# A vision tower on one core: ScalarE restores the attention penalty, and five other moves

## The chip, the cores and the metric

The kernel runs on one core of a Trainium2 chip. The metric is the device time of one execution in microseconds (us). The kernel before was timed in three runs, the changed kernel in the same way; medians are compared.

## The reference

32 images of 64 x 64 x 3 are cut into 16 patches each, 512 tokens in all, and go through an embedding and two attention blocks. All arithmetic is fp32. Cut to what matters:

```python
h = patches @ W + b + pos_emb                      # 512 tokens x 192
a = softmax(q @ k.T / 4) @ v                       # 12 heads of 16; within segments (images)
h = layernorm(h + a @ Wo.T + bo)
probs = softmax(h @ Wg.T + bg)                     # 8 experts, the two best are kept
hw = (h @ A + ba) * combine                        # rank 16 per expert
qkv = h @ Wqkv.T + bqkv + 2 * (hw @ Bm + combine @ bb)
h = layernorm(h + softmax(q @ k.T / 4) @ v @ Wproj.T + bproj)
```

In both attentions every token sees the 16 tokens of its own image and no others.

## The kernel before

The 512 tokens are four tiles of 128. Each tile goes through two units, one per attention block: units 0 to 3 are the first block of the four tiles, units 4 to 7 ("gated", because they hold the choice of experts) the second. The code writes each engine's order out by hand; engines meet by semaphores alone, and each engine runs its own list strictly in order.

**Start.** SP and ACT load the pixels and the embedding weights in six slices `xw[:, c]` (L172 on SP: slices 0, 2, 4; L254 to L256 on ACT: 1, 3, 5). PE runs 37 idle products (WARM, L468), then 24 embedding products (L472), slice by slice, four tiles in each.

**A unit on PE.** Its steps are, by the helpers' names and the lines of their products: `turn_h` (L485) turns h; ACT copies the result to hT (`turned_h`, L266). `first_keys` (L513) makes keys, which DVE spreads to kxa (L337). `queries_keys` (L524) makes, in two calls, the rest of keys and queries; ACT copies them (L274, L277, L280), and POOL spreads the remaining keys to kxb (L229). `other_images` (L566, L567) puts -1e30 in the PSUM tile of the scores, S, wherever query and key are of different images; pairs of images share a 32-row block. `scores` (L575, L577, L582) adds the products of queries and keys on top. `values` (L538) makes v, which ACT copies to vy in four parts (L290). DVE reduces S to its largest value (top, L342), subtracts (sc, L344), ACT takes exponentials (prob, L296), DVE transposes (probT, L349), `context` (L600) multiplies with vy, DVE divides (rden L354, cx L356) and transposes (cxT, L362), `output` (L611) projects. DVE adds h (y, L369), takes moments (st L385, mv L387), and POOL normalizes (veps L235, rstd L237, h L242).

**The gate.** For units 4 to 7 PE also runs `gate` (L549) into PSUM bank G. DVE finds the two best experts (t L397, lg L399, rep L401, zap L404, chosen L407), ACT takes the exponentials (L301), DVE makes comb and hw (grec L413, comb L416, hw L419), PE turns both (`turn_gated`, L556 and L557), and ACT copies them (L306, L307) for the following `first_keys`.

**The order.** An iteration t on PE finishes unit t's scores and starts unit t + 1 (L632 to L647):

```python
turn_h(t + 1); queries_keys(t, BC); [gate(t + 1)]; queries_keys(t, QC)
other_images(t); context(t - 1); values(t); [turn_gated(t + 1)]
scores(t); first_keys(t + 1); output(t - 1)
```

ACT (L312 to L323): values(t-1), exps(t-1), turned_h(t+1), keys(t), [gate_exps], queries(t), [turned_gated]. DVE (L434 to L448): residual(t-2), [two_greatest], moments(t-2), [weighted], context(t-1), turned_context(t-1), softmax_shift(t) (top and sc), spread_keys(t+1), turned_probs(t). POOL (L245 to L248): spread_keys(t), normed(t-2). Brackets stand for t + 1 of 4 or more. Two waits matter below: `first_keys(u)` waits for the division cx of unit u - 2, whose PSUM bank it writes, and `turn_h(u)` of a gated unit waits for POOL's normalization of the same tile.

Of the kernel before, what the change touches and what calls it, by code (L numbers as in the profile page):

```python
# [32 lines left out]
EPS = 1e-5  # L33
WARM = 37
NEG = -3.0e38
# [21 lines left out]
ALLC = 2 * WC + ER + EXPERTS  # L57
XW = TOKENS + D


# [5 lines left out]
def tower(nc, xw_d, posb_d, w1_d, w2_d, gw_d, lb_d, bias_d, bb_d, out_d):  # L66
    with ExitStack() as ctx:
# [6 lines left out]
        def sem(name):  # L74
# [17 lines left out]
        image = sb("image", [ROWS + 2, P], BF16)  # L92
        other = sb("other", [ROWS + 2, 2 * GW], BF16)
        minus_half = sb("minus_half", [P, 1])

# [22 lines left out]
        rep = sb("rep", [P, TILES, 8])  # L118
        zap = sb("zap", [P, TILES, 2 * EXPERTS])
        chosen = sb("chosen", [P, TILES, EXPERTS])  # L120
        ge = sb("ge", [P, TILES, EXPERTS])
# [6 lines left out]
        S = bank("ps_s", 2)  # L128
        QK, V, CX, Y, T, G = [bank("ps_" + n) for n in ("qk", "v", "cx", "y", "t", "g")]
        scores_ps = S[:, S0:S0 + KEYS].rearrange("p (b k) -> p b k", b=HEADS)  # L130
        ctx_ps = CX[0:HALF, 0:CC * CS * CXW].rearrange("p (b d) -> p b d", d=HD1)

        xw_in = [sem(f"xw_in{c}") for c in range(FC)]
        posb_in, w1qk_in, w1vo_in, w2_in, gw_in, lb_in, bias_in, bb_in = [
            sem(n) for n in ("posb_in", "w1qk_in", "w1vo_in", "w2_in", "gw_in", "lb_in", "bias_in", "bb_in")]
# [13 lines left out]
        kxb_ok, veps_ok, rstd_ok, norm_ok = [sem(n) for n in ("kxb_ok", "veps_ok", "rstd_ok", "norm_ok")]  # L149
        bc_ps, last_vy_ok, last_ok, out_done = [sem(n) for n in ("bc_ps", "last_vy_ok", "last_ok", "out_done")]  # L150

# [17 lines left out]
        @block.sync  # L169
        def _(sp):  # L170
            for c in range(0, FC, 2):
                sp.dma_start(xw[:, c], xw_d[c]).then_inc(xw_in[c], 16)  # L172
            sp.dma_start(w1[0:HALF, :, 0:VC], w1_d[:, :, 0:VC]).then_inc(w1qk_in, 16)
            sp.dma_start(weights[ONE:ONE + 1, 1, :], bias_d).then_inc(bias_in, 16)
            sp.dma_start(w1[0:HALF, :, VC:WC], w1_d[:, :, VC:WC]).then_inc(w1vo_in, 16)
            sp.dma_start(gw[0:HALF], gw_d).then_inc(gw_in, 16)
            sp.dma_start(weights[HALF:HALF + EXPERTS, 0, WC:WC + OC], bb_d).then_inc(bb_in, 16)
            sp.dma_start(lb[:], lb_d).then_inc(lb_in, 16)
            sp.dma_start(w2[0:HALF], w2_d).then_inc(w2_in, 16)
            for g in range(TILES):  # L180
# [71 lines left out]
        @block.scalar  # L252
        def _(act):
            act.dma_start(xw[:, 1], xw_d[1]).then_inc(xw_in[1], 16)  # L254
            act.dma_start(xw[:, 3], xw_d[3]).then_inc(xw_in[3], 16)
# [38 lines left out]
            def exps(u):  # L294
                act.wait_ge(sub_ok, u + 1)
                act.activation(prob[:, u], sc[:, u], ACT.Exp, scale=ATT_SCALE).then_inc(p_ok, 1)  # L296

            def gate_exps(u):
                g = u - TILES
                act.wait_ge(lg_ok, g + 1)  # L300
                act.activation(ge[:, g], lg[:, g, 0:EXPERTS], ACT.Exp, accum_out=gsum[:, g]).then_inc(ge_ok, 1)  # L301
# [7 lines left out]

            constants()  # L310
            turned_h(0)
            for t in range(UNITS):  # L312
                if t >= 1:
                    values(t - 1)
                    exps(t - 1)
                if t + 1 < UNITS:
                    turned_h(t + 1)
                keys(t)
                if gated(t + 1):
                    gate_exps(t + 1)  # L320
                queries(t)
                if gated(t + 1):
                    turned_gated(t + 1)  # L323
# [4 lines left out]
        def _(dve):  # L328
# [65 lines left out]
            def two_greatest(u):  # L394
                g = u - TILES
                dve.wait_ge(g_ps, g + 1)
                dve.max(t8[:, g], G[:, ER:ER + EXPERTS]).then_inc(t8_ok, 1)  # L397
                dve.wait_ge(t8_ok, g + 1)
                dve.tensor_scalar(lg[:, g, 0:EXPERTS], G[:, ER:ER + EXPERTS], t8[:, g, 0:1], None,  # L399
                                  ALU.subtract).then_inc(lg_ok, 1)  # L400
                dve.tensor_scalar(rep[:, g, 0:2], t8[:, g, 0:2], t8[:, g, 0:1], None, ALU.subtract).then_inc(rep_ok, 1)  # L401
                dve.wait_ge(lg_ok, g + 1)
                dve.wait_ge(rep_ok, g + 1)
                dve.match_replace(out=zap[:, g], in_to_replace=rep[:, g], in_values=lg[:, g],  # L404
                                  imm_value=TAKEN).then_inc(zap_ok, 1)
                dve.wait_ge(zap_ok, g + 1)
                dve.tensor_tensor(chosen[:, g], zap[:, g, 0:EXPERTS], lg[:, g, 0:EXPERTS],  # L407
                                  ALU.not_equal).then_inc(chosen_ok, 1)

            def weighted(u):  # L410
                g = u - TILES
                dve.wait_ge(ge_ok, g + 1)
                dve.reciprocal(grec[:, g], gsum[:, g]).then_inc(grec_ok, 1)  # L413
                dve.wait_ge(grec_ok, g + 1)
                dve.wait_ge(chosen_ok, g + 1)
                dve.scalar_tensor_tensor(out=comb[:, g], in0=ge[:, g], scalar=grec[:, g], in1=chosen[:, g],  # L416
                                         op0=ALU.mult, op1=ALU.mult).then_inc(comb_ok, 1)
# [9 lines left out]
            dve.memset(rep[:], NEG).then_inc(pads_ok, 1)  # L427
            dve.memset(zap[:], NEG).then_inc(pads_ok, 1)
            for g in range(TILES):
                embedded(g)  # L430
            dve.wait_ge(head_ok, 3)
            dve.wait_ge(pads_ok, 3)
            spread_keys(0)
            for t in range(LAST):  # L434
                if t >= 2:
                    residual(t - 2)
                if gated(t + 1):
# [9 lines left out]
                spread_keys(t + 1)  # L447
                turned_probs(t)  # L448
            residual(LAST - 2)
            moments(LAST - 2)  # L450
# [14 lines left out]
        def _(pe):  # L465
# [4 lines left out]
            def embed(c, g):  # L470
                pe.wait_ge(xw_in[c], 16)
                last = pe.matmul(embedding_bank(g)[:, 0:D], xw[:, c, g * P:(g + 1) * P], xw[:, c, TOKENS:XW],  # L472
                                 start=(c == 0), stop=(c == FC - 1))
# [84 lines left out]

            def other_images(u):
                if u == 0:  # L560
                    pe.wait_ge(const_ok, 1)
                else:
                    pe.wait_ge(sub_ok, u)
# [3 lines left out]
                pe.matmul(S[:, 512:512 + GW], image[ROWS:ROWS + 2], other[ROWS:ROWS + 2, 0:GW], start=True, stop=False,  # L567
                          skip_group_check=True)

            def scores(u):  # L570
                pe.wait_ge(q_ok, u + 1)
                pe.wait_ge(kxa_ok, u + 1)
                for m in range(PAIRS):
                    r = slice(32 * m, 32 * m + 32)
# [48 lines left out]
            for c in range(FC - 1):  # L623
                for g in range(TILES):
                    embed(c, g)
            for g in range(TILES - 1):
                embed(FC - 1, g)
            pe.wait_ge(ident_ok, 1)
            turn_h(0)
            embed(FC - 1, TILES - 1)  # L630
            first_keys(0)
            for t in range(LAST):  # L632
                turn_h(t + 1)
                queries_keys(t, BC)
                if gated(t + 1):
                    gate(t + 1)
                queries_keys(t, QC)
                other_images(t)
                if t >= 1:
                    context(t - 1)  # L640
                values(t)
                if gated(t + 1):
                    turn_gated(t + 1)
                scores(t)
                first_keys(t + 1)
                if t >= 1:
# [57 lines left out]
```

## Time and profile before

| what | us |
|---|---|
| median of three runs (71.03 to 71.39) | 71.17 |
| the profiled execution's own time | 71.45 |
| its span | 69.2 |
| busy PE, PE's weight loads | 60.9, 52.1 |
| busy DVE, ACT, POOL | 45.1, 27.6, 26.4 |

The span runs from the first to the last recorded instruction; some 2.2 us of the profiled execution's time lie around it. PE is busy 88% of the span, but its products overlap in the records, so the busy time says how seldom it waits, not how fast it works. Steps of PE are better measured by the chain of waits, which gives each step the time by which it moves the end.

### The profile page before, as it was taken

To read this page: it belongs to the slowest core of one execution; us is meant where nothing else is said; L and a number is where in the kernel's file an instruction comes from. 1 tells how busy PE (TensorE), PEld (TensorE's weight loads), DVE (VectorE), ACT (ScalarE), POOL (GpSimd) and SP (SyncE) were. 2 spreads that over 40 slices of the span, in tenths; PEclk is the share of its full clock that TensorE was granted. 3 is DMA by queue.
4 is the path that set the end of the run, shared out by engine and by line. 5 is a ranking of instruction groups with operands and counts; after the bars stand their busy time and mean duration, and the time that the engine had idled before them with its cause. 6 is when DMAs were issued, how large, how long until landed. Compare 5 with 4: busy or idle time off the path is not lost.

```text
span 69.2 us, 1891 instructions
## 1 busy us (share of the span) xinstructions
PE 60.9 (88%) x749; PEld 52.1 (75%) x749; DVE 45.1 (65%) x129; ACT 27.6 (40%) x89; POOL 26.4 (38%) x53
## 2 busy tenths in 40 slices
PE   3999999999979999996799969999999999989500
PEld 4999999877757987784499838985998598879400
DVE  3800000541576998969987799689968987896740
ACT  0280000034783765722491519453925484060000
POOL 6995003004114038406800573048206815810440
PEclk9999999999999999999999999999999999999996
DMA  0899999910000000000000000000000010010011
GB/s 0 236 408 413 369 291 310 245 27 0 0 0 0 0 9 0 0 0 0 9 0 0 5 0 5 0 9 0 0 0 0 9 57 0 0 57 9 0 57 57
DMA packets 2586, 4.47 MB, mean 65 GB/s; under 512 B 265, under 2 KB 1481, under 8 KB 2578
## 3 DMA queue, kind: packets, MB, share of 16 engines
q1 hardware_dynamic: 2002, 3.08, 14.8%
q10 hardware_dynamic: 576, 1.28, 5.0%
q8 instruction: 6, 0.10, 0.7%
q14 instruction: 2, 0.02, 0.1%
HBM read 3.96 MB, written 0.39 MB: 63 GB/s over the span
## 4 chain that ended last, share of the span: by engine, by line
PE 64%; DVE 20%; issue 6%; ACT 4%; POOL 1%; POOLq 1%; DVEq 0%
PE ps_qk L524 8%; PE ps_cx L513 7%; PE ps_v L538 7%; PE ps_t L468 6%; PE ps_cx L600 6%; PE ps_y L611 5%; PE ps_qk L472 3%; PE ps_g L549 3%; PE ps_cx L472 3%; PE ps_v L472 3%; DVE sc L344 2%; DVE chosen L407 2%; PE ps_y L472 2%; DVE top L342 2%; DVE probT L349 2%
## 5 line engine op out<-in xcount | busy, mean ns | idle before, releaser
L229 POOL TENSOR_TENSOR kxb<-k,head 64x512 f32<-64x512 f32 x8 | 8.3, 1034 | 28.3 <-ACT k L274 28.3
L290 ACT ACTIVATE vy<-ps_v 32x192 f32<-32x192 f32 x30 | 9.8, 328 | 2.7 <-PE ps_v L538 2.3
L524 PE MATMUL ps_qk<-hT,weights 97*128 97x128 f32 (+2 forms) x60 | 8.6, 274 | 0.0
L524 PEld LDWEIGHTS ps_qk<-hT,weights 97*128 97x128 f32 (+2 forms) x60 | 7.7, 190 | 0.0
L538 PE MATMUL ps_v<-weights,hT 97*128 97x192 f32 (+2 forms) x32 | 7.4, 352 | 0.0
L468 PE MATMUL ps_t<-idle 128*128 128x128 bf16 x65 | 6.0, 271 | 1.0 <-DVE idle L423 1.0
L333 DVE TENSOR_TENSOR h<-ps_qk,pos 128x192 f32<-128x192 f32 x1 | 0.4, 358 | 9.4 <-PE ps_qk L472 9.4
L468 PEld LDWEIGHTS ps_t<-idle 128*128 128x128 bf16 x65 | 5.6, 125 | 1.1 <-DVE idle L423 1.0
L242 POOL TENSOR_SCALAR h<-y,mv,rstd 128x192 f32<-128x192 f32 x6 | 6.2, 1026 | 0.7
L342 DVE TENSOR_REDUCE top<-ps_s 128x12 f32<-128x384 f32 x8 | 4.4, 556 | 2.9 <-PE ps_s L582 2.7
L513 PE MATMUL ps_cx<-hT,weights 97*128 97x128 f32 (+2 forms) x32 | 5.6, 296 | 0.7
L513 PEld LDWEIGHTS ps_cx<-hT,weights 97*128 97x128 f32 (+2 forms) x32 | 4.2, 189 | 2.6 <-issue 2.1
L600 PE MATMUL ps_cx<-vy,probT 128*32 128x68 f32 x192 | 5.4, 226 | 0.7 <-DVE probT L349 0.7
L266 ACT ACTIVATE hT<-ps_t 96x256 f32<-96x256 f32 x6 | 2.3, 379 | 9.1 <-PE ps_t L485 8.9
L337 DVE TENSOR_TENSOR kxa<-ps_cx,head 128x512 f32<-128x512 f32 x8 | 5.5, 682 | 0.6 <-PE ps_cx L513 0.6
L611 PE MATMUL ps_y<-weights,cxT 96*128 96x192 f32 (+1 forms) x28 | 5.8, 329 | 0.0
L296 ACT ACTIVATE prob<-sc 128x384 f32<-128x384 f32 x8 | 4.2, 523 | 4.0 <-DVE sc L344 3.9
L538 PEld LDWEIGHTS ps_v<-weights,hT 97*128 97x128 f32 (+2 forms) x32 | 5.0, 189 | 0.9 <-issue 0.2
L600 PEld LDWEIGHTS ps_cx<-vy,probT 128*32 128x32 f32 x192 | 4.0, 109 | 1.7 <-DVE probT L349 1.0
L349 DVE STREAM_TRANSPOSE probT<-prob 128x384 f32<-128x384 f32 x8 | 4.6, 578 | 0.7 <-ACT prob L296 0.6
L274 ACT ACTIVATE k<-ps_qk 64x128 f32<-64x128 f32 x8 | 2.2, 273 | 7.1 <-PE ps_qk L524 7.0
L237 POOL TENSOR_TENSOR rstd<-veps,minus_half 128x1 f32<-128x1 f32 x8 | 4.5, 568 | 0.7
(102 smaller groups left out, 127.7 us busy)
## 6 DMA issues: line engine op xcount, KB each, us to landing
xw<-in_xw ACTq DMA_DIRECT2D x3, 352.0 KB, 5.8
xw<-in_xw SPq DMA_DIRECT2D x3, 352.0 KB, 5.3
weights<-in_w SPq DMA_DIRECT2D x2, 288.0 KB, 8.1
weights<-in_w SPq DMA_DIRECT2D x1, 576.0 KB, 9.0
out<-h SPq DMA_DIRECT2D x4, 96.0 KB, 1.6
lb<-in_lb SPq DMA_DIRECT2D x1, 288.0 KB, 7.4
posb<-in_posb ACTq DMA_DIRECT2D x1, 192.0 KB, 8.2
weights<-in_gw SPq DMA_DIRECT2D x1, 102.0 KB, 7.7
```

Source lines behind the costliest of these rows:

```text
L229: pool.tensor_tensor(kxb[:, u], k2[:, u].unsqueeze(1).to_broadcast([DB, GROUP, P]), head4[0:DB].unsqueeze(2).to_broadcast([DB, GROUP, P]), ...
L242: pool.tensor_scalar(h[:, u + TILES], y[:, u], mv[:, u, 0:1], rstd[:, u], ALU.subtract, ALU.mult).then_inc(norm_ok, 1)
L290: last = act.activation(vy[32 * m:32 * m + 32, u % 2, :, m, 0:HD], V[32 * m:32 * m + 32, 0:D].rearrange("p (h d) -> p h d", h=HEADS), ACT. ...
L342: dve.tensor_reduce(top[:, u], scores_ps, AX_X, ALU.max).then_inc(top_ok, 1)
L349: dve.transpose(probT[:, u].rearrange("p h q -> p (h q)"), prob[:, u].rearrange("p h k -> p (h k)")).then_inc(pT_ok, 1)
L468: pe.matmul(T[:, 0:P], idle[:], idle[:], start=True, stop=True)
L472: last = pe.matmul(embedding_bank(g)[:, 0:D], xw[:, c, g * P:(g + 1) * P], xw[:, c, TOKENS:XW], start=(c == 0), stop=(c == FC - 1))
L513: last = pe.matmul(CX[:, K1:K1 + P], w[:, KC:KC + P], a, start=(i == 0), stop=(i == len(parts) - 1))
L524: last = pe.matmul(out[:, c:c + P], w[:, c:c + P], a, start=(i == 0), stop=(i == len(parts) - 1))
L538: last = pe.matmul(V[:, 0:D], a, w[:, VC:VC + D], start=(i == 0), stop=(i == len(parts) - 1))
L600: last = pe.matmul(out, probT[:, u, slot(hd)], vy[:, u % 2, hd], start=True, stop=True)
L611: last = pe.matmul(output_bank(u)[:, 0:D], cxT[0:rows, u, c, :], w[0:rows, c, OC:OC + D], start=(c == 0 and u != LAST), stop=(c == 1), ski ...
```

## The change

In words, part by part:

- `WARM` goes from 37 to 31 idle products.
- Slice 0 of the pixels comes as two transfers: SP brings tiles 0 and 1 and the weights, ACT, ahead of its other slices, tiles 2 and 3. The slice's columns are put in another order on the host.
- PE makes the penalty once, ahead of the last slice's embedding. ACT copies it from S to an SBUF tile, `mask`. For units 1 to 7 ACT copies it back from `mask` to S as soon as DVE has subtracted, and `scores` waits for that.
- PE runs `turn_h` two units ahead, between `first_keys` and `output`, and `values` before `context`.
- ACT copies the turned h before it takes the exponentials.
- DVE transposes the probabilities at the head of the next iteration and adds the residual at the end of the iteration, one iteration sooner.
- The gate's `zap` and `chosen` lie in PSUM bank G instead of SBUF.

```diff
-WARM = 37
+WARM = 31
+XA = TOKENS // 2 + D
...
+        mask = sb("mask", [P, HEADS, PAIR])
...
-        zap = sb("zap", [P, TILES, 2 * EXPERTS])
-        chosen = sb("chosen", [P, TILES, EXPERTS])
...
+        zap = G[:, 2 * P:2 * P + 2 * EXPERTS]
+        chosen = G[:, 2 * P + 2 * EXPERTS:2 * P + 3 * EXPERTS]
...
-            for c in range(0, FC, 2):
-                sp.dma_start(xw[:, c], xw_d[c]).then_inc(xw_in[c], 16)
+            sp.dma_start(xw[:, 0, 0:XA], xw_d[0, :, 0:XA]).then_inc(xw_in[0], 16)
+            sp.dma_start(xw[:, 2], xw_d[2]).then_inc(xw_in[2], 16)
+            sp.dma_start(xw[:, 4], xw_d[4]).then_inc(xw_in[4], 16)
...
+            act.dma_start(xw[:, 0, XA:XW], xw_d[0, :, XA:XW]).then_inc(other_x_in, 16)
             act.dma_start(xw[:, 1], xw_d[1]).then_inc(xw_in[1], 16)
...
+            def keep_mask():
+                act.wait_ge(mask_ps, 1)
+                act.activation(mask[:], scores_ps, ACT.Copy).then_inc(mask_ok, 1)
+
+            def other_images(u):
+                act.wait_ge(sub_ok, u)
+                act.wait_ge(mask_ok, 1)
+                act.activation(scores_ps, mask[:], ACT.Copy).then_inc(mask_in, 1)
...
             constants()
+            keep_mask()
             turned_h(0)
             for t in range(UNITS):
                 if t >= 1:
                     values(t - 1)
-                    exps(t - 1)
                 if t + 1 < UNITS:
                     turned_h(t + 1)
+                if t >= 1:
+                    exps(t - 1)
+                    other_images(t)
                 keys(t)
...
-            dve.memset(zap[:], NEG).then_inc(pads_ok, 1)
...
             for t in range(LAST):
-                if t >= 2:
-                    residual(t - 2)
+                if t >= 1:
+                    turned_probs(t - 1)
...
                 spread_keys(t + 1)
-                turned_probs(t)
-            residual(LAST - 2)
+                if t >= 1:
+                    residual(t - 1)
+            turned_probs(LAST - 1)
...
             def scores(u):
...
+                if u == 0:
+                    pe.wait_ge(mask_ok, 1)
+                else:
+                    pe.wait_ge(mask_in, u)
...
+            other_images()
             for g in range(TILES - 1):
                 embed(FC - 1, g)
...
             first_keys(0)
+            turn_h(1)
             for t in range(LAST):
-                turn_h(t + 1)
                 queries_keys(t, BC)
                 if gated(t + 1):
                     gate(t + 1)
                 queries_keys(t, QC)
-                other_images(t)
+                values(t)
                 if t >= 1:
                     context(t - 1)
-                values(t)
                 if gated(t + 1):
                     turn_gated(t + 1)
                 scores(t)
                 first_keys(t + 1)
+                if t + 1 < LAST:
+                    turn_h(t + 2)
                 if t >= 1:
                     output(t - 1)
             queries_keys(LAST, BC)
             queries_keys(LAST, QC)
-            other_images(LAST)
             context(LAST - 1)
```

## Rows read from the trace of the kernel before

**Rows 1.** Stretches between `first_keys`: length, busy PE, PEld, DVE, ACT, POOL, clock, DMA.
```profile
17.96:22.51 4.55, 4.07 (x72) 3.25 (x68) 3.40 (x7) 2.68 (x9) 1.03 (x1) 1.00 0.00 0
22.51:27.18 4.67, 4.67 (x77) 3.88 (x73) 4.19 (x10) 2.92 (x10) 1.72 (x3) 1.00 0.02 4
27.18:34.44 7.26, 6.02 (x82) 4.53 (x79) 6.35 (x20) 3.29 (x13) 3.72 (x6) 1.00 0.00 0
34.44:41.89 7.45, 6.67 (x86) 5.54 (x87) 6.12 (x20) 3.65 (x14) 2.85 (x5) 1.00 0.02 3
41.89:48.55 6.66, 6.51 (x87) 5.55 (x87) 5.70 (x20) 3.65 (x14) 2.67 (x5) 1.00 0.02 4
```
**Rows 2.** The chain that ended last: start us, us that the step held it, what.
```profile
25.81 0.85 PE ps_v L538 x4
...
49.45 0.66 PE ps_y L611 x4
50.11 0.22 PE ps_t L485 x2
50.33 0.67 PE ps_qk L524 x6
51.00 0.53 PE ps_g L549 x4
...
52.20 0.16 PE ps_s L566
52.36 0.66 PE ps_cx L600 x24
```
**Rows 3.** The timeline, iterations 0 and 2: start us, duration, engine, line, what, its wait.
```profile
17.60 0.15 PEld L582 LDWEIGHTS ps_s<-kxb,q 64*32 64x32 f32 x8 [0.30 <-POOL kxb L229]
...
18.69 0.56 DVE L344 TENSOR_TENSOR sc<-ps_s,top 128x384 f32<-128x384 f32 x1
...
25.03 0.27 ACT L274 ACTIVATE k<-ps_qk 64x128 f32<-64x128 f32 x1 [0.29 <-PE ps_qk L524]
...
25.13 0.68 PE L600 MATMUL ps_cx<-vy,probT 128*32 128x68 f32 x24
...
25.38 1.03 POOL L229 TENSOR_TENSOR kxb<-k,head 64x512 f32<-64x512 f32 x1 [3.76 <-ACT k L274]
...
26.15 0.42 DVE L356 TENSOR_TENSOR cx<-ps_cx,rden 96x256 f32<-96x256 f32 x1
...
27.37 1.03 POOL L242 TENSOR_SCALAR h<-y,mv,rstd 128x192 f32<-128x192 f32 x1
```
**Rows 4.** ScalarE's exponentials in the page's table of groups: busy us, mean ns, idle before.
```profile
L296 ACT ACTIVATE prob<-sc 128x384 f32<-128x384 f32 x8 | 4.2, 523 | 4.0 <-DVE sc L344 3.9
```
**Rows 5.** The timeline of the gate, iterations 3 and 5.
```profile
29.46 0.73 PE L549 MATMUL ps_g<-weights,hT 96*128 96x136 f32 x4
...
31.03 1.03 POOL L229 TENSOR_TENSOR kxb<-k,head 64x512 f32<-64x512 f32 x1 [2.63 <-ACT k L274]
...
31.18 0.92 DVE L407 TENSOR_TENSOR chosen<-zap,lg 128x8 f32<-128x8 f32 x1
...
33.27 0.33 PE L556 MATMUL ps_g<-ident,hw 128*128 128x128 f32 x1 [0.97 <-DVE hw L419]
...
45.12 0.23 DVE L399 TENSOR_SCALAR lg<-ps_g,t 128x8 f32<-128x8 f32 x1
...
45.86 0.17 DVE L407 TENSOR_TENSOR chosen<-zap,lg 128x8 f32<-128x8 f32 x1
```
**Rows 6.** The chain from PE's first product on; SP's three pixel transfers, issue to landing.
```profile
1.04 4.13 PE ps_t L468 x37
...
5.91 0.64 PE ps_cx L472 x2
...
6.97 0.33 PE ps_y L472 x2
...
DMA to landing us min/median/max: 4.0/5.3/6.7
```

More of the change, by code:

```diff
@@ L133, in tower @@
         xw_in = [sem(f"xw_in{c}") for c in range(FC)]
+        other_x_in = sem("other_x_in")
         posb_in, w1qk_in, w1vo_in, w2_in, gw_in, lb_in, bias_in, bb_in = [
@@ L149, in tower @@
         kxb_ok, veps_ok, rstd_ok, norm_ok = [sem(n) for n in ("kxb_ok", "veps_ok", "rstd_ok", "norm_ok")]
-        bc_ps, last_vy_ok, last_ok, out_done = [sem(n) for n in ("bc_ps", "last_vy_ok", "last_ok", "out_done")]
+        mask_ps, mask_ok, mask_in, bc_ps, last_vy_ok, last_ok, out_done = [
+            sem(n) for n in ("mask_ps", "mask_ok", "mask_in", "bc_ps", "last_vy_ok", "last_ok", "out_done")]
         def embedding_bank(g):
@@ L403, in two_greatest @@
                 dve.wait_ge(rep_ok, g + 1)
-                dve.match_replace(out=zap[:, g], in_to_replace=rep[:, g], in_values=lg[:, g],
+                dve.match_replace(out=zap, in_to_replace=rep[:, g], in_values=lg[:, g],
                                   imm_value=TAKEN).then_inc(zap_ok, 1)
                 dve.wait_ge(zap_ok, g + 1)
-                dve.tensor_tensor(chosen[:, g], zap[:, g, 0:EXPERTS], lg[:, g, 0:EXPERTS],
+                dve.tensor_tensor(chosen, zap[:, 0:EXPERTS], lg[:, g, 0:EXPERTS],
                                   ALU.not_equal).then_inc(chosen_ok, 1)
@@ L415, in weighted @@
                 dve.wait_ge(chosen_ok, g + 1)
-                dve.scalar_tensor_tensor(out=comb[:, g], in0=ge[:, g], scalar=grec[:, g], in1=chosen[:, g],
+                dve.scalar_tensor_tensor(out=comb[:, g], in0=ge[:, g], scalar=grec[:, g], in1=chosen,
                                          op0=ALU.mult, op1=ALU.mult).then_inc(comb_ok, 1)
@@ L431, in _ @@
             dve.wait_ge(head_ok, 3)
-            dve.wait_ge(pads_ok, 3)
+            dve.wait_ge(pads_ok, 2)
             spread_keys(0)
             for t in range(LAST):
-                if t >= 2:
-                    residual(t - 2)
+                if t >= 1:
+                    turned_probs(t - 1)
                 if gated(t + 1):
@@ L471, in embed @@
                 pe.wait_ge(xw_in[c], 16)
-                last = pe.matmul(embedding_bank(g)[:, 0:D], xw[:, c, g * P:(g + 1) * P], xw[:, c, TOKENS:XW],
+                if c == 0 and g == TILES // 2:
+                    pe.wait_ge(other_x_in, 16)
+                x = g * P if g < TILES // 2 else g * P + D
+                last = pe.matmul(embedding_bank(g)[:, 0:D], xw[:, c, x:x + P], xw[:, c, TOKENS // 2:XA],
                                  start=(c == 0), stop=(c == FC - 1))
@@ L557, in turn_gated, with other_images @@
                 pe.transpose(G[0:EXPERTS, P:2 * P], comb[:, g], ident[:]).then_inc(gT_ps, 1)
[L559 to L563, printed above, removed]
+            def other_images():
+                pe.wait_ge(const_ok, 1)
                 pe.matmul(S[:, S0:S0 + 2 * GW], image[0:2], other[0:2], start=True, stop=False, skip_group_check=True)
                 pe.matmul(S[:, 512:512 + GW], image[ROWS:ROWS + 2], other[ROWS:ROWS + 2, 0:GW], start=True, stop=False,
-                          skip_group_check=True)
+                          skip_group_check=True).then_inc(mask_ps, 1)
             def scores(u):
@@ L671 @@
     x = a["x"].reshape(IMAGES, side, PATCH, side, PATCH, CH).transpose(2, 4, 5, 0, 1, 3).reshape(FC, P, TOKENS)
-    xw = np.concatenate([x, a["L0_tok_W"].reshape(FC, P, D)], 2)
+    xw = np.concatenate([x[..., :TOKENS // 2], a["L0_tok_W"].reshape(FC, P, D), x[..., TOKENS // 2:]], 2)
     posb = np.stack([np.tile(a["L0_tok_pos_emb"], (P // NTOK, 1)), np.broadcast_to(a["L0_tok_b"], (P, D))], 1)
```

## The prediction

> **What bounds the kernel.** I read the chain of waits first: it runs through PE for 64% of the span. So I cut the span at each `first_keys` and read the busy time between the cuts [rows 1]: the reader should compare the length of a stretch with what PE had to do in it. Iteration 2 (4.67 us) and iteration 5 (6.66) have PE busy to the end; there only less work on PE helps. Iteration 1 (4.55) holds 0.48 us of waiting. Iterations 3 and 4 take 7.26 and 7.45, though 4 has the same steps as 5: 0.79 is waiting, and in 3 it is more. The chain gives PE's steps [rows 2]: values 0.85 (four products), output 0.66, turning h 0.22, a call of `queries_keys` 0.67 for six products (0.45 for four), gate 0.53, penalty 0.16, context 0.66. The timeline [rows 3, 5] gives what waits.
>
> I call the start of `first_keys(t)` F(t), and walk from one to the next with the new orders. The walk uses the trace's durations only.
>
> **Start: 0.17 sooner.** 37 idle products hold PE 4.13 us, 0.112 each [rows 6]; six fewer end at 4.50 instead of 5.17. SP's three slices land 4.0, 5.3 and 6.7 us after issues at 0.8, 1.2 and 1.7 [rows 6], so at 4.8, 6.5 and 8.4, some 1.8 us apart while ACT's queue shares the bandwidth. SP's part of slice 0 is now 448 of 704 columns, so I estimate that it lands 0.36 of 1.8 sooner, near 4.15, and ACT's smaller part before it: the pixels are there at 4.50. But PE is at its slow level then: an embedding product pair takes 0.64 early and 0.33 from 6.97 on [rows 6], which are the two levels, 1.2 and 2.4 GHz, though the page's clock row shows full speed throughout; by the durations the rise was near 6.6. If it stays there, the 0.67 us gained are slow ones and are worth half: 0.33. Bounds: 0.67 if the rise comes by 4.5, nothing if it comes as much later as the idle products are fewer. I take 0.33. The penalty's products, 0.16, now stand ahead of the last slice. Net −0.17. The copy to `mask` (ACT) and the extra transfer issue lie in ACT's idle time while pixels are embedded; without that cover each would cost about 0.5.
>
> **Iteration 0: nothing.** The 0.16 of penalty is gone from between queries and values, but `scores` waits for POOL's kxb anyway [rows 3], and kxb hangs on ACT's copy of the keys, which does not move.
>
> **ScalarE's penalty copy** has no row before. Bounds: below it ACT's copy of 64x128 keys (0.27), above it DVE's pass over the same 128x384 scores (0.56) [rows 3]. The nearest row is ACT's own pass over 128x384, 0.52 [rows 4]. I take that, with about 0.02 between operations. The Trainium skill (ScalarE: Activation LUTs, "Step-by-step: what each stage is for") says that ScalarE writes PSUM with less latency than SBUF; no row here shows it, and by it the sum would be a tenth or two lower.
>
> **Iteration 1: 0.33 sooner.** New chain from F(1): DVE finishes sc at 1.29 (18.69 + 0.56, F(1) being 17.96) [rows 3]; ACT, which now copies the turned h first, is free for the exponentials at 1.37, for the penalty at 1.92, for keys at 2.45. From keys to kxb it is 0.35, kxb takes 1.03 [rows 3]: 3.83. The last third of `scores` starts 0.04 later and `first_keys` 0.35 after that (17.60 to 17.96): 4.22 instead of 4.55. PE's own work would allow 3.9, so ACT and POOL bind here. Placing values ahead of context removes the old wait: the probabilities are turned when values are done.
>
> **Iteration 2: 0.08 later.** PE's sum falls to 4.51, but `first_keys(3)` must wait for cx of unit 1. From the start of context to the end of cx are 1.44 us (25.13 to 26.57) [rows 3], with 0.05 for the semaphore 1.49. After context PE has only `scores` to do: 27.18 − 25.13 − 0.85 − 0.60, hence about 0.60, with context 1.26. Values used to fill this gap and now stand ahead. So 4.51 + 0.24 = 4.75. On DVE cx and its transposition now hold back unit 1's top to F(2) + 0.30; sc ends 1.16 later, at 1.46, exponentials begin at 1.49, the penalty at 2.04, keys at 2.58 (qk's products are done at 2.40).
>
> **Iteration 3: 0.45 sooner.** `turn_h(4)` waits for POOL's normalization: kxb starts at F(2) + 2.93, the normalization ends 3.02 after it (25.38 to 28.40) [rows 3], that is 1.20 after F(3); PE is there at 0.64. So it starts at 1.25, then 0.22, output 0.66, 0.45: the gate starts at 2.58. In the trace it starts at 29.46, and `turn_gated` 3.81 later, at 33.27, waiting for hw [rows 5]. What of the 3.81 changes: chosen, with both inputs in SBUF, took 0.92 instead of 0.17 and ended within 0.04 of POOL's kxb (31.03 + 1.03) [rows 5]. With an input in PSUM it should not be held (sc, one input in each, keeps its 0.56 beside POOL's work): −0.75. DVE's first gate operation started 0.77 after the gate's start, whose products had themselves just waited; now the turned probabilities, late because ACT turns h first, let it start at 0.65: −0.12. PSUM itself costs: lg, which reads PSUM, takes 0.23, chosen 0.17 [rows 5], so 0.06 each for chosen and comb: +0.12. That leaves 3.06, and from there to `first_keys` 1.17 as before (33.27 to 34.44). 2.58 + 3.06 + 1.17 = 6.81 instead of 7.26.
>
> **Iteration 4: 0.95 sooner.** POOL ends the normalization 0.3 after F(4) and is in time for `turn_h(5)`; ACT's exponentials are later but with the gate's products in between keys come at F + 3.65, and the penalty copy is done at 2.75: 0.9 of slack. The wait for hw goes: DVE's gate takes 3.81 − 0.75 − 0.77 − 0.06 (semaphore) = 2.23 undisturbed, 2.35 with PSUM's share, while after the gate PE has 0.67 + 1.18 + 0.66 = 2.51 to do (1.18 is values with six products). 6.66 − 0.16 = 6.50 instead of 7.45. Cover gone: a disturbance of DVE over 0.15 would be paid in full.
>
> **Iterations 5 and 6: 0.16 sooner each**, the penalty's products alone. **The rest: about nothing**: unit 7's context could start 0.16 sooner, but residual and turned probabilities on DVE let it start 0.08 sooner, and keys after the penalty copy make kxb late by 0.1.
>
> **Sum.** −0.17 − 0.33 + 0.08 − 0.45 − 0.95 − 0.32 + 0.02 = −2.12. Against the profiled execution's own 71.45 this is 69.33; that execution stands 0.28 over the median, so against the median 69.05, rounded 69.1.
>
> A rule against the change: that PSUM operands cost lg's 0.06 more is measured. The Trainium skill (VectorE: DVE Perf Modes, "The TRN2 errata") makes the fixed part 62 cycles longer from PSUM, an estimate of 0.065; if the output in PSUM paid it as well, the sum would be 0.07 higher in iteration 3, 69.2 in all.
>
> **Rivals.**
> 1. PSUM marks do not free chosen. For it: only one operand moves, lg stays in SBUF. Against: sc above. In iteration 3 of the walk chosen starts 0.2 after kxb's start (31.18 − 31.03 in the trace, 0.15) and ends with it: +0.65; in iteration 4 it starts just before kxb. 69.75.
> 2. ACT and DVE take over from PE: residual now stands ahead of turning the probabilities, and the penalty ahead of keys. About 0.2 in each of iterations 1, 2, 3 and the end: 69.9. For: the ungated stretches have no slack (iteration 2). Against: gated ones have 0.9.
> 3. More gain: the clock rises early, and penalty copies are short: 0.33 + 0.3, 68.4.
> 4. Slower: the penalty copy is long. Place: ACT, between exponentials and keys, with kxb and `scores` behind keys. Each extra microsecond is paid in full in iterations 1, 2 and the end, beyond 0.4 in 3, beyond 0.9 in 4 to 6. With d for what it takes over 0.52, that is 3d, then (d − 0.4), then 3(d − 0.9). From 1.14 us on the gain is gone (3 x 0.62 + 0.22 = 2.08); at 1.5 the time is 69.1 + 2.94 + 0.58 + 0.24 = 72.9. Against: no ACT row on 384 elements is over 0.52; only the four-part copy of v takes 1.35.
>
> **Chances.** Forecast 0.64, rival 1 0.10, rival 2 0.15, rival 3 0.05, rival 4 0.03, no difference 0.03. Below 0.5% (0.36 us) of 71.17 this kernel's measurement tells nothing. Faster 0.92, same 0.04, slower 0.04. The range takes in rival 1 and 2, the clock's and the copy's bounds: 68.4 to 70.0.
>
> **What would show it.** No penalty products between queries and values; seven ACT copies of 128x384 near 0.5; chosen near 0.23 in all four gates; `turn_h(4)` waiting about 0.6 for POOL; `first_keys` of units 2 and 3 waiting for kxb and cx; iterations 4 to 6 at 6.5. It is wrong if the gated iterations stay over 6.6, if the copies exceed 0.9, or if the embedding starts later than 4.6.

## The result, and the profile after

The changed kernel takes 68.28 us (median of four runs, 68.16 to 68.33) against 71.1 for the kernel before (with a fourth run of it, at 70.43); the ratio is 0.961, interval 0.954 to 0.968. The forecast, 69.1 with 68.4 to 70.0, had the direction and three quarters of the size; the time lies 0.12 us below the range. Two later comparisons of the same kernel gave medians of 68.99 (ratio 0.971, 0.964 to 0.978) and 69.03 (0.961, 0.954 to 0.968), with single runs from 68.06 to 69.95. What differs between the profiles of these runs is the start, as the experiments show; that is one of the two main things learned here. The other is that the gated iterations now hang on DVE's gate, where the forecast had PE.

The profiled execution took 68.33 us, span 66.1, against 71.45 and 69.2. Its stretches between the first rows of `first_keys`, iterations 1 to 6, and what follows (columns as in [rows 1]):

```profile
17.30:21.39 4.09, 3.93 (x70) 3.05 (x67) 3.06 (x7) 3.25 (x11) 1.03 (x1) 1.00 0.00 0
21.39:26.02 4.63, 4.36 (x74) 3.69 (x71) 3.90 (x11) 3.35 (x11) 1.70 (x3) 1.00 0.01 4
26.02:32.80 6.78, 5.40 (x77) 4.36 (x77) 5.84 (x21) 2.73 (x11) 3.59 (x6) 1.00 0.00 0
32.80:39.44 6.64, 6.20 (x85) 5.35 (x85) 5.54 (x20) 3.92 (x15) 2.83 (x5) 1.00 0.02 5
39.44:45.85 6.41, 6.19 (x84) 5.34 (x85) 5.54 (x20) 3.91 (x15) 2.59 (x5) 1.00 0.01 3
45.85:52.27 6.42, 6.20 (x84) 5.34 (x85) 5.55 (x20) 3.92 (x15) 2.82 (x5) 1.00 0.00 0
52.27:66.10 13.83, 9.52 (x140) 8.38 (x140) 9.45 (x25) 4.10 (x12) 4.95 (x9) 1.00 0.09 31
```

The lengths answer to 4.55, 4.67, 7.26, 7.45 and 6.66 [rows 1]; iteration 6 was 6.65 and the rest 14.00. With the penalty copies ACT is busier by 0.26 to 0.57 in each but iteration 3, where it is less busy by 0.56. F(0), the start of the first `first_keys`, moved from 14.30 to 13.64. Term by term, in us:

| term | forecast | measured |
|---|---|---|
| start, to F(0) | −0.17 | −0.66 |
| iteration 0 | 0 | 0.00 |
| iteration 1 | −0.33 | −0.46 |
| iteration 2 | +0.08 | −0.04 |
| iteration 3 | −0.45 | −0.48 |
| iteration 4 | −0.95 | −0.81 |
| iterations 5 and 6 | −0.32 | −0.48 |
| the rest | +0.02 | −0.17 |
| sum | −2.12 | −3.10 |

Behind F(0) the gain is 2.44 (forecast 1.95). Seven of the later profiles (e2, e3, e5, e6, e8, e10, e15) are of slow runs, over 1.5% above the fastest of their kernel, which the ratios below leave out and the medians do not; what they lost lies ahead of F(0), and the four other profiles with the changed start have F(0) at 13.48 to 14.46.

The timeline of the gate in iteration 3 is to be read beside [rows 5]:

```profile
28.67 0.63 PE L573 MATMUL ps_g<-weights,hT 96*128 96x136 f32 x4
...
30.14 1.03 POOL L235 TENSOR_TENSOR kxb<-k,head 64x512 f32<-64x512 f32 x1 [2.88 <-ACT k L281]
...
30.29 0.17 DVE L427 TENSOR_TENSOR ps_g<-ps_g,lg 128x8 f32<-128x8 f32 x1
...
31.63 0.33 PE L580 MATMUL ps_g<-ident,hw 128*128 128x128 f32 x1 [0.62 <-DVE hw L439]
```

chosen (now named after its bank) starts 0.15 after kxb, as before, and takes 0.17 instead of 0.92. The wait for hw has not gone from the later ones. Iterations 4 and 5:

```profile
36.93 0.17 DVE L427 TENSOR_TENSOR ps_g<-ps_g,lg 128x8 f32<-128x8 f32 x1 [0.25 <-DVE ps_g L424]
...
38.26 0.33 PE L580 MATMUL ps_g<-ident,hw 128*128 128x128 f32 x1 [0.30 <-DVE hw L439]
...
44.68 0.14 PEld L580 LDWEIGHTS ps_g<-ident,hw 128*128 128x128 f32 x1 [0.24 <-DVE hw L439]
```

In iterations 3, 5 and 6 `turn_gated` starts 2.96 after the gate, in iteration 4 3.18 after it, and in all four the chain of waits goes through DVE's gate. Before, it stayed on PE there in iterations 5 and 6, with 3.19 from the gate to `turn_gated`.

The timeline of iterations 1 and 2 has ScalarE's new order and copy:

```profile
18.26 0.38 ACT L273 ACTIVATE hT<-ps_t 96x256 f32<-96x256 f32 x1 [0.76 <-PE ps_t L509]
...
18.62 0.52 ACT L303 ACTIVATE prob<-sc 128x384 f32<-128x384 f32 x1
...
19.05 0.48 ACT L313 ACTIVATE ps_s<-mask 128x384 f32<-128x384 f32 x1
...
19.55 0.27 ACT L281 ACTIVATE k<-ps_qk 64x128 f32<-64x128 f32 x1
...
23.68 0.82 PE L562 MATMUL ps_v<-weights,hT 96*128 96x192 f32 x4
...
24.43 0.67 PE L625 MATMUL ps_cx<-vy,probT 128*32 128x68 f32 x24
...
27.31 0.42 PE L509 MATMUL ps_t<-ident,h 128*96 128x128 f32 x2 [0.61 <-POOL h L248]
```

The copy takes 0.48, and starts 0.43 after the exponentials, though these are written down as 0.52 long: in the trace the two overlap by 0.09. Values give way to context after 0.75, not 0.85. `turn_h(4)` waits 0.61 for POOL, as forecast.

### The profile page after: what moved, and what is told of

Same layout as the page of the kernel before. It is cut to its first block, busy times and chain, and to the rows that moved or that the text cites. A ratio compares the mean times of both kernels' runs of the same rounds, so it can differ in the third digit from the quotient of the medians.

```text
span 66.1 us, 1867 instructions
## 1 busy us (share of the span) xinstructions
PE 57.6 (87%) x729; PEld 49.6 (75%) x729; DVE 43.0 (65%) x128; ACT 30.1 (45%) x97; POOL 26.4 (40%) x53
## 2 busy tenths in 40 slices
DMA packets 2730, 4.47 MB, mean 68 GB/s; under 512 B 281, under 2 KB 1753, under 8 KB 2722
## 4 chain that ended last, share of the span: by engine, by line
PE 53%; DVE 20%; POOL 9%; issue 8%; ACT 5%; POOLq 1%; DVEq 0%
PE ps_cx L537 9%; PE ps_qk L548 7%; PE ps_y L636 6%; PE ps_t L488 5%; POOL kxb L235 5%; PE ps_qk L496 4%; PE ps_cx L496 3%; PE ps_v L496 3%; PE ps_g L573 3%; PE ps_t L509 3%; PE ps_y L496 2%; DVE st L405 2%; PE ps_cx L625 2%; PE ps_g L580 2%; DVE hw L439 2%
## 5 line engine op out<-in xcount | busy, mean ns | idle before, releaser
L562 PE MATMUL ps_v<-weights,hT 97*128 97x192 f32 (+2 forms) x32 | 6.6, 329 | 0.0
L488 PE MATMUL ps_t<-idle 128*128 128x128 bf16 x59 | 5.4, 268 | 1.0 <-DVE idle L443 1.0
L488 PEld LDWEIGHTS ps_t<-idle 128*128 128x128 bf16 x59 | 5.0, 125 | 1.1 <-DVE idle L443 1.0
L364 DVE TENSOR_TENSOR sc<-ps_s,top 128x384 f32<-128x384 f32 x8 | 4.5, 558 | 0.3
```

Of the source, the lines that this page charges most:

```text
L488: pe.matmul(T[:, 0:P], idle[:], idle[:], start=True, stop=True)
L562: last = pe.matmul(V[:, 0:D], a, w[:, VC:VC + D], start=(i == 0), stop=(i == len(parts) - 1))
```

## The experiments

"Behind F(0)" below is the span less F(0); "loop" is F(7) − F(0). In every kernel whose loop is that of the changed kernel (six profiles: the changed kernel three times, e7, e9, e10) the loop is 38.59 to 38.63 us; in every one whose loop is that of before (four: before, e6, e13, e14) it is 40.90 or 40.91. So one profile tells two loops apart to 0.05 us, while the whole time needs many runs.

| run | edit | F(0) | loop | rest | median | ratio to before |
|---|---|---|---|---|---|---|
| before | | 14.30 | 40.90 | 14.0 | 71.1 | |
| changed | | 13.64 | 38.63 | 13.8 | 68.28 | 0.961 |
| e2 | penalty on PE | 16.38 | 39.50 | 14.0 | 68.99 | 0.972 |
| e3 | values after context | 15.80 | 39.09 | 13.8 | 69.46 | 0.975 |
| e4 | h turned late | 13.48 | 39.05 | 13.9 | 68.86 | 0.969 |
| e5 | changed, again | 14.86 | 38.62 | 13.8 | 68.99 | 0.971 |
| e6 | before + both edits of the start | 14.83 | 40.91 | 14.1 | 71.17 | 1.001 |
| e7 | changed, 37 idle products | 15.06 | 38.59 | 13.9 | 69.13 | 0.979 |
| e8 | marks in SBUF | 16.42 | 40.47 | 13.9 | 71.39 | 0.998 |
| e9 | changed, start of before | 13.69 | 38.61 | 13.9 | 68.75 | 0.968 |
| e10 | changed, slice 0 whole | 15.98 | 38.61 | 13.8 | 68.69 | 0.966 |
| e11 | before + marks in PSUM | 14.11 | 39.27 | 14.0 | 69.33 | 0.976 |
| e12 | DVE's old order | 14.08 | 38.61 | 13.9 | 68.64 | 0.968 |
| e13 | before + split | 13.95 | 40.90 | 14.1 | 71.09 | 0.998 |
| e14 | before + 31 idle products | 13.81 | 40.91 | 14.1 | 71.01 | 0.998 |
| e15 | changed, third time | 14.55 | 38.61 | 13.8 | 69.03 | 0.961 |
| e16 | ACT's old order | 14.46 | 40.48 | 13.9 | 70.62 | 0.991 |

Half the widths of the ratios' intervals are 0.004 to 0.011; e2 to e4 are told by their loops.

**e8: marks back in SBUF** (written down before as e1, which has no result).

```diff
-        zap = G[:, 2 * P:2 * P + 2 * EXPERTS]
-        chosen = G[:, 2 * P + 2 * EXPERTS:2 * P + 3 * EXPERTS]
+        zap = sb("zap", [P, 2 * EXPERTS])[:]
+        chosen = sb("chosen", [P, EXPERTS])[:]
```

> The changed kernel with only zap and chosen back in SBUF (the edit of e1). Theory A (an operation with two SBUF inputs waits for POOL's kxb, one with a PSUM input does not): in iterations 3 and 4 of the changed kernel chosen starts 0.15 after kxb, so it should last until kxb ends, near 0.9 instead of 0.17, and each of the two iterations should be about 0.7 us longer; comb about 0.15 longer in iterations 5 and 6. Behind first_keys(0) 53.9 to 54.3 us instead of 52.5. Theory B (chance): chosen stays at 0.17 and that part at 52.5.

Iterations 3 to 6 took 7.54, 7.38, 6.59 and 6.59 instead of 6.78, 6.64, 6.41 and 6.42: 1.84 in the loop, and 54.3 behind F(0), the upper end of what theory A said. It holds. Iterations 3 and 5 in e8's timeline:

```profile
32.92 1.03 POOL L235 TENSOR_TENSOR kxb<-k,head 64x512 f32<-64x512 f32 x1 [2.88 <-ACT k L281]
...
33.06 0.92 DVE L427 TENSOR_TENSOR chosen<-zap,lg 128x8 f32<-128x8 f32 x1
...
47.69 1.04 POOL L235 TENSOR_TENSOR kxb<-k,head 64x512 f32<-64x512 f32 x1 [3.73 <-ACT k L281]
...
48.35 0.40 DVE L436 SCALAR_TENSOR_TENSOR comb<-ge,grec,chosen 128x8 f32<-128x8 f32 x1
```

chosen ends at 33.98, kxb at 33.95. Only the place of zap and chosen differs from the changed kernel, so the hold comes from that. For chosen its output moves with its input; comb tells the two apart. It writes SBUF in both kernels and runs beside kxb in both, and takes 0.40 in e8, where it reads chosen from SBUF, against 0.22 in the changed kernel. So the second SBUF input is what holds it.

**e11: the marks alone**, the reverse of that diff applied to the kernel before.

> The kernel before with only zap and chosen in PSUM. Theory A (the marks are the largest part, worth 0.75 in iteration 3 and 0.6 or so in iteration 4, where a wait of 0.35 remains, and nothing in 5 and 6, which PE fills): iteration 3 6.5 instead of 7.26, iteration 4 6.8 to 6.9 instead of 7.45, 5 and 6 at 6.65: 1.3 to 1.4 us below before, ratio 0.981. Theory B (they are worth that only together with the new order of the engines, since another wait ends as late): under 0.5 us.

The loop fell by 1.63, iterations 3 and 4 to 6.51 and 6.69. Theory A holds, with more than the 1.3 to 1.4 it said: this one edit, which moves 24 columns, is two thirds of the gain behind F(0). The whole time agrees, 0.976 (0.969 to 0.983).

**e2: the penalty on PE in every unit**, without ScalarE's copies.

```diff
             queries_keys(t, QC)
+            other_images(t)
             values(t)
...
-                    other_images(t)
                 keys(t)
```

> The changed kernel with PE's penalty products back in every unit (between queries and values) and without ScalarE's copies. Theory A (PE's 0.16 is paid wherever PE is never idle, and ScalarE's copy binds in the ungated iterations): iterations 4 to 6 and the end 0.16 longer each, iteration 1 up to 0.3 shorter because keys are copied earlier, the start the same: 68.5 to 68.8. Theory B (the copy binds nowhere): 0.16 longer in six places, 69.2 to 69.3. Theory C (the copies cost as much as the products): 68.3.

Theory A fails, and B fits no better in its places. Iterations 4 to 6 took 6.68 each: 0.04 more in 4, 0.27 in 5 and 6, not 0.16. In these three PE no longer waits for hw, and `turn_gated` starts 3.22 after the gate; the changed kernel has 3.18 of iteration 4 in DVE's gate already, hence the 0.04. The timeline of e2 shows where the rest is: values start at 27.03 and give way to context at 27.88, 0.85, where they take 0.75 in the changed kernel. Iteration 1 became longer, 4.40 against 4.09, and iteration 2 5.03 against 4.63, while iteration 3 gained 0.41. In 1 and 2 kxb did come early, but context started 0.3 and 0.4 later after F, behind penalty and values, and `first_keys` then waited for cx (0.32). In the loop that is 0.87. So the copy on ACT binds less than I had it, and the products on PE more.

**e3: context ahead of values.**

```diff
-                values(t)
                 if t >= 1:
                     context(t - 1)
+                values(t)
```

> The changed kernel with context ahead of values again. Theory A (values covers the turning of the probabilities, and its four or six products cost 0.1 less when they follow other large products than when they follow context): iteration 1 about 0.4 longer, iteration 2 the same (a wait for probabilities against the wait for cx), iterations 4 to 6 0.1 longer each: 68.9 to 69.2. Theory B (iterations 4 to 6 became shorter than forecast, 6.41 instead of 6.50, for another reason): those three stay at 6.41, in all 68.7.

Iteration 1 took 4.56 (+0.47), iteration 2 4.71 (+0.08), iteration 3 6.72 (−0.06), iterations 4 to 6 6.62, 6.41 and 6.41, unchanged. So the order is worth 0.46, all of it ahead of the gated iterations, and theory B holds for the rest. In iterations 5 and 6 the 0.10 that values cost less behind the queries buys nothing: in e3 as in the changed kernel `turn_gated` starts 2.96 after the gate, when hw is there, and only the wait of its weight load differs, 0.17 against 0.24.

**e4: h turned after output.**

```diff
-                if t + 1 < LAST:
-                    turn_h(t + 2)
                 if t >= 1:
                     output(t - 1)
+                if t + 1 < LAST:
+                    turn_h(t + 2)
```

> The changed kernel with turn_h(t+2) after output(t-1) instead of ahead of it. Theory A (turning sooner is worth nothing by itself; in iteration 3 PE only stands 0.6 before POOL's normalization, with output behind it in its queue): iteration 3 about 0.5 shorter, all others the same: 67.7 to 67.9. Theory B (ScalarE's copy of the turned h, now 0.65 later, pushes exponentials and penalty back): 0.1 to 0.4 longer in the ungated iterations, 68.3 to 68.9.

Theory A fails, and B as to the place. Iteration 3 stayed at 6.78, and 4, 5 and 6 grew to 6.76, 6.56 and 6.56, by 0.14 each in 5 and 6; the ungated ones stayed within 0.02. The chain of waits of e4 in iteration 5 shows how:

```profile
41.50 0.52 ACT prob L303
...
42.05 0.58 DVE probT L369
42.62 0.07 DVE t L417
```

It is theory B's mechanism, in the gated iterations. ACT's copy of the turned h comes later and the exponentials with it, DVE turns the probabilities later, and t, the gate's first step on DVE, starts 0.85 after the gate's products instead of 0.67. hw is late by as much as that costs: `turn_gated` starts 3.10 after the gate instead of 2.96, which is the 0.14. In iteration 3 the same loss (3.14 against 2.96) is made up because the gate starts 0.18 sooner.

**e16: ScalarE's old order**, exponentials and penalty ahead of the turned h.

```diff
-                if t + 1 < UNITS:
-                    turned_h(t + 1)
                 if t >= 1:
                     exps(t - 1)
                     other_images(t)
+                if t + 1 < UNITS:
+                    turned_h(t + 1)
```

> The changed kernel with ScalarE's exponentials and penalty copy ahead of the copy of the turned h. Theory A (the turned h is not urgent in the ungated iterations; in iteration 3 the gate waits for it, and the exponentials need not wait for it): iteration 3 0.1 to 0.4 shorter, since turning the probabilities no longer delays the gate, or longer by as much where hT then comes after the gate's turn on PE; the others the same within 0.1. Theory B (the order matters in every gated iteration, because hT late exposes the gate's weight load): 0.1 longer in iterations 4 to 6.

B holds, four times as large: iterations 4 to 6 took 7.04, 6.85 and 6.85, the loop 1.86 more. The timeline of e16 in iteration 5 (the first row is ACT's penalty copy):

```profile
42.92 0.47 ACT L313 ACTIVATE ps_s<-mask 128x384 f32<-128x384 f32 x1
...
43.42 0.38 ACT L273 ACTIVATE hT<-ps_t 96x256 f32<-96x256 f32 x1
...
43.86 0.73 PE L573 MATMUL ps_g<-weights,hT 96*128 96x136 f32 x4 [0.17 <-ACT hT L273]
...
44.63 0.17 DVE L417 MAX8 t<-ps_g 128x8 f32<-128x8 f32 x1 [0.72 <-PE ps_g L573]
```

The copy stands in front of hT, so the gate waits for ACT, and DVE's gate for that: the gate starts 2.62 after the iteration's start instead of 2.28, and t 0.77 after the gate instead of 0.67. Iterations 1 and 3 grew too, by 0.35 and 0.22. With ScalarE's old order the loop is 0.42 shorter than before's, although the marks alone gave 1.63; so the rest of the change loses 1.2 with that order. That it is the penalty on ACT that needs the turned h ahead of it is what the timeline suggests; no run has the old order with the penalty on PE.

**e12: DVE's old order.**

```diff
-                if t >= 1:
-                    turned_probs(t - 1)
+                if t >= 2:
+                    residual(t - 2)
...
-                if t >= 1:
-                    residual(t - 1)
-            turned_probs(LAST - 1)
+                turned_probs(t)
+            residual(LAST - 2)
```

> The changed kernel with DVE's order of before (residual at the head of the iteration, probabilities turned at its end). Theory A (adding the residual sooner is what lets POOL's normalization end before turn_h of the second block, and turning the probabilities at once costs nothing): with the old order y of unit 0 and its normalization come at the same time as now, since the moments stood behind the turned probabilities anyway; but the residual of unit t-2 now delays t: iteration 3 within 0.2 of 6.78, the others within 0.1. Theory B (DVE's place for the residual binds): iterations 3 to 6 0.3 longer each.

All iterations stayed within 0.03 of the changed kernel's. Theory A; this part is worth nothing.

**The start: e6, e7, e13, e14, e9, e10**, and the changed kernel again, e5 and e15. The edits are `WARM` (31 or 37) and one against two transfers of slice 0.

> The changed kernel itself once more, beside the next three kernels. The profiles so far put first_keys(0) at 14.30 (before), 13.64 (changed), 16.38, 15.80 and 13.48 us (three variants with the changed start), and the embedding's products fall from 0.64 to 0.33 a pair at 6.6, 5.3, 9.9 or so, 8.7 and 4.9 us. Theory A (when PE's clock rises varies from run to run and no part of the change moves it): over the runs the times spread by 1 us and more, from about 68.0 to 71.5, while the part of the profile behind first_keys(0) stays at 52.5 within 0.1. Theory B (the changed kernel always gets its clock by 5.3): all runs within 68.1 to 68.4, as in the first four.

Of the five times given there for the clock, 9.9 and 8.7 are misread: in e2 and e3 PE stood for slice 1, and the clock had risen near 5.5 and 4.2. Theory A holds: behind F(0) e5 has 52.5 again, and its times spread from 68.12 to 69.95.

> The kernel before with the two changes of the start alone: 31 idle products and slice 0 in two transfers. Theory A (the embedding starts 0.67 sooner, and while the clock is low that is worth half; the rise is a matter of the run): 0.35 to 0.65 below the kernel before in the median, 70.6 to 70.9 against 71.26, with a wider spread than before, since more of the embedding lies where the clock may still be low. Theory B (the clock's rise comes with the embedding's own products, so an earlier start pulls it forward): 0.65 or more below in every run, and the first pair alone is slow.

> The changed kernel with 37 idle products. Theory A: the embedding starts at 5.17 again; in runs with a late rise it is 0.33 longer than the changed kernel, in runs with an early one 0.67; median 68.7 to 69.2. Theory B: 0.67 longer in every run, 68.95. If six more idle products brought an earlier rise, it would be no slower, 68.3.

> The changed kernel with the start of before: 37 idle products and slice 0 in one transfer. Theory A (the split puts slice 1 behind two other transfers, it lands up to 3 us late in some runs, and the embedding waits for it; the rest of the change is worth 2.4 us in every run): slice 1 in time as in before, first_keys(0) near 13.9 to 14.5, 2.3 to 2.5 us below the kernel before in the median, ratio near 0.966, and a narrower spread than the changed kernel. Theory B (late slices are a matter of the chip and the run, not of the split): the same waits for slice 1 as in the changed kernel, ratio about 0.971 or above.

> The changed kernel with slice 0 in one transfer and 31 idle products. Theory A: slice 0 lands near 4.8, so PE stands 0.3 us after its idle products; slice 1 is in time; the embedding ends where it does with 37 idle products or up to 0.3 sooner; ratio 0.962 to 0.967. Theory B: as the changed kernel, 0.971.

> The kernel before with slice 0 in two transfers, 37 idle products. In the nine profiles with the split so far PE waited for slice 1 in eight (0.2 to 3.2 us), and POOL's pos began at 11.2 to 14.4; in the four with a whole slice 0 it never waited for slice 1 and pos began at 10.5 to 10.8. Theory A (the split alone makes ACT's queue late): PE waits for slice 1 or pos begins after 11.2; 0.2 to 1 us above the kernel before. Theory B (the split is harmless, the late slices came from an embedding that starts too early or from the chip): pos before 11.2 and the time of before within 0.2.

> The kernel before with 31 idle products, slice 0 whole. Theory A (slice 0 lands at 4.8, PE stands 0.3 to 0.6 and then starts at the low clock more often): no wait for slice 1, pos at 10.5 to 10.8, median from 0.3 below to 0.3 above the kernel before, wider spread. Theory B (fewer idle products is a plain gain of 0.33): 0.3 below in most runs.

> The changed kernel a third time. Theory A (its start varies, the rest does not): times from 68.1 to 70, ratio 0.962 to 0.972, first_keys(7) minus first_keys(0) 38.63 within 0.05. Theory B (the first timing was right and the second disturbed): all within 68.1 to 68.5.

By the whole time the start's edits are worth nothing: 1.001 (0.996 to 1.006) together, 0.998 (0.994 to 1.002) each alone. So neither theory of e6 holds; e13 came out by its theory B, e14 and e15 by their theories A, though e14's spread was not wider. e7's ratio, 0.979 (0.9725 to 0.9845), overlaps with e5's beside it.

Part of the change is in none of e6, e13 and e14: the penalty ahead of the last slice. The chain of waits of the changed kernel there:

```profile
11.10 0.33 PE ps_y L496 x2
11.43 0.16 PE ps_s L587
11.59 0.57 PE ps_qk L496 x2
```

Besides its own 0.16, the pair behind it takes 0.57 instead of 0.33. The last slice starts 0.40 later for the penalty, in this profile and in the other ten that have it there.

The traces show two more things that vary from run to run and are larger than the edit. The first is PE's clock, read from the length of an embedding pair. The chain of waits of e10, PE on its first pixel slices:

```profile
5.15 1.01 PE ps_qk L493 x2
6.16 0.64 PE ps_cx L493 x2
6.80 0.64 PE ps_v L493 x2
7.44 0.64 PE ps_y L493 x2
8.08 0.64 PE ps_qk L493 x2
8.72 0.50 PE ps_cx L493 x2
9.21 0.33 PE ps_v L493 x2
```

Here it rose near 8.9; before near 6.6 [rows 6], in the changed kernel's profiles near 5.1, 6.5 (e5) and 7.0 (e15), and in e3, e4, e7, e8 and e9 before the second pair. In e9 it rose near 4.0, within the idle products, whose 37 took 3.65 instead of 4.13. e10 and e9 differ in six idle products and the wait behind them, and ran on the same chip: 15.98 against 13.69 at F(0). In e10 slice 0 came after the idle products and PE stood 0.6; in e9 only its first weight load waited, 0.2. Whether the pause made e10's clock later is not shown; e14 (pause 0.2) had its rise near 5.9. But the pause can't be the whole of it: at 4.0, where e9's clock rose, PE had done the same in both, and the three profiles of the changed kernel differ by 1.9 with no pause ahead of the rise.

The second is ACT's queue of transfers. In all ten profiles of the changed start pos, which needs posb, began at 11.05 to 14.43, and in seven of them PE waited 0.2 to 3.2 us for a slice of the pixels other than the first; with slice 0 whole (before, e9, e10, e11, e14) pos began at 10.47 to 10.83 and PE waited for no later slice. In e2, e6 and e7 the chain of waits starts with posb itself, which landed 10.0 to 11.6 after its issue. The chain of waits of e5:

```profile
1.22 5.92 DMA xw<-in_xw
...
7.18 0.59 PE ps_qk L496 x2
```

Slice 1, issued at 1.22 behind ACT's part of slice 0, landed at 7.14; in e8 at 8.56; in the kernel before, where it came first on ACT's queue, 4.2 after its issue, at 5.00. Over all profiles it landed at 5.72 to 8.56 in the twelve with the split and at 4.84 to 5.28 in the five without. With the split and 37 idle products, e7 waited 0.8 for it and e13, where it landed at 5.72, not at all. So theory A of e9 and e10 holds for the waits and not for the time: the ratios 0.968 and 0.966 do not differ from 0.971 and 0.961 of the changed kernel. No version was shown to beat it.

## Why the prediction was wrong

The profiled execution was to take 69.33 and took 68.33. The 1.00 has two equal parts, 0.49 ahead of F(0) and 0.49 behind it; with either alone the time would have stayed in the range.

**The start failed in two terms, of opposite sign.** It said −0.17, which was −0.33 for an earlier embedding worth half, at a fixed rise of the clock near 6.6, and +0.16 for the penalty. The profile had −0.66: the embedding began 0.64 sooner, the clock rose near 5.1, worth another 0.42, and the penalty cost 0.40. The 0.42 is luck: other profiles of the same start have the rise up to 7.0 and F(0) from 13.48 to 16.42, and by the whole time the edits of the start without the penalty measure as 0. The rise of one trace was taken as a constant of the kernel, with bounds of 0.33 around it, where F(0) varies by 2.9. That the pixels would be there at 4.50 was right for slice 0 (the chain has its first pair at 4.53), but the estimate never asked for slice 1, one place further back in ACT's queue. The range held 69.0, where two of three medians lie, and not 68.28.

**Behind F(0) the waits for kxb, cx and POOL were right; the step "the wait for hw goes" failed, and sizes were off.**
- The gated iterations: the forecast set 2.35 of DVE's gate against 2.51 that PE has to do behind its gate, and so let PE bind, at 6.50. But DVE starts 0.67 after the gate's start, where PE's products end 0.47 after it. Counted from one point, with the forecast's own numbers, DVE needs 0.65 + 2.35 + 0.06 = 3.06 and PE 0.53 + 2.51 = 3.04: there was no slack. In the profile DVE's 2.96 binds: 2.28 to the gate, 2.96, and 1.17 to the next `first_keys` make the 6.41 of iterations 5 and 6. PE's own work between the two fell to under 2.9. Of the variants of the changed kernel only e2, with the penalty back on PE, has PE bind (3.22).
- Penalty: the products were priced at the 0.16 at which the chain of waits holds them [rows 2]. Taking them out is worth 0.27 per gated iteration (e2), since values lose 0.10 as well. That is 0.16 in iterations 5 and 6 and most of the 0.19 of the rest.
- ScalarE's copy was right (0.48, forecast 0.52), but successive copies overlap: exponentials, penalty and keys took 0.93 (18.62 to 19.55), forecast 1.08. With kxb behind them that is the 0.13 of iteration 1.
- Iteration 2: the wait for cx was there (0.3 us on the list of PE's waits), but the values ahead of it took 0.75 for 0.85.
- Iteration 3, 6.78 for 6.81: the gate starts at 2.65 after F(3) (forecast 2.58), `turn_gated` 2.96 later (3.06), `first_keys` 1.17 after that (1.17). The 0.12 for operands in PSUM did not come: chosen takes 0.17 and comb 0.22, as in SBUF. The wait for POOL was right to 0.01.
- Iteration 4 was to lose its whole wait and take 6.50; it took 6.64, over the 6.6 that the prediction named as a sign that it is wrong. 0.25 of idle time before chosen stayed, the "disturbance of DVE" that was to be paid in full: 0.23 more than iteration 5. It hangs on a place in DVE's list and not on an operation. All 17 profiles have it, 0.22 to 0.37 long, before DVE's 57th recorded operation: that is chosen in thirteen of them, and the operation before it, on zap, in the four whose list has one memset more in front. 0.64 to 0.74 after that operation starts, each of the 17 traces has an 8 KB transfer of instructions on queue 14. So a load of code may be the cause; no run tests it.
- Marks in PSUM: rival 1 is refuted by e8 and e11. The rule of the Trainium skill (VectorE: DVE Perf Modes, "The TRN2 errata"), 62 cycles more from PSUM, is not seen on these operations of 8 columns, which have one input of two there: chosen takes 0.17 and comb 0.22, against 0.17 and 0.23 all in SBUF and not held. So lg's 0.23 against 0.17 was no sign of PSUM's price; rep, of lg's kind and all in SBUF, takes 0.22.
- The Trainium skill (ScalarE: Activation LUTs, "Step-by-step: what each stage is for") has ScalarE writing PSUM faster than SBUF: the copy from `mask` to PSUM takes 0.48, the exponentials from SBUF to SBUF 0.52, and the copy the other way, PSUM to `mask`, 0.49. The trace agrees weakly: 0.04 for another function, 0.01 for the same one.
- Rival 3 (0.05) had the time, 68.4, and half of its reasons: an early clock, but copies only 0.04 shorter. Rival 2 (0.15) and rival 4 (0.03) did not come as told, though for iterations 4 to 6 rival 2's "DVE takes over from PE" is what happened, at a lower level. e16 shows that its other half was near: with ScalarE's old order the penalty copy does bind, by 0.43 in each gated iteration.
- Of the reordering I priced no part by itself. Values ahead of context is worth 0.46, h turned sooner 0.42, DVE's order 0. The parts undone one at a time add up to 5.45 in the loop, for a gain of 2.27 there: they cover one another.

## What to carry to other kernels

Look for a DVE operation with two SBUF inputs that ends with a POOL operation: moving one small input to PSUM took 0.75 us off each of two iterations here and cost nothing. A step of PE can cost more than the chain gives it: the two penalty products hold 0.16, and without them their neighbours run faster too. When two engines race to one meeting point, count both from the same instant; an engine with 0.16 of slack on paper was the one that bound. Cut the span where the part that varies from run to run ends, and compare the parts: a loop repeats to 0.04 us where the start varies by 3.

## What the runs showed of the hardware that was not expected

- The rise of PE's clock came between 4.0 and 8.9 us in profiles of kernels with the same first instruction on PE at 1.04, while the row of the granted clock read 1.00 in these stretches.
- One more transfer of 128 KB at the head of ACT's queue went with slice 1 landing at 5.72 to 8.56 instead of 4.84 to 5.28, though all transfers together move the same 4.47 MB.
- fp32 values products took 0.75 a group of four behind other fp32 products (iterations 2 and 3), 0.85 behind the two bf16 penalty products or behind context. Behind the same penalty an fp32 embedding pair took 0.57 instead of 0.33.
- In all 17 profiles DVE stood idle for 0.22 to 0.37 before its 57th recorded operation, whichever operation that was, and an 8 KB transfer of instructions began 0.64 to 0.74 after the operation's start.
